# A three-part kernel (convolution mixer, attention, experts): gates and masks applied in place image by image, and batch statistics of the hidden layer from the matrix of input products

### What is the reference?

```python
x1, x2, x3, x4 = jnp.split(x, 4, axis=1)               # x: (32, 128, 32, 32)
xa1 = x1 * sigmoid(conv(relu(bn(conv(x1, pa_w1))), pa_w2))
xa2 = relu(bn(conv(x2, la_w, padding=(1, 1))))
xm = blurpool(maxpool3(x3))
gate = sigmoid(bn(xh1 + xw1 + xh2 + xw2))              # four depthwise convs of xm, (32, 32, 11, 11)
xa3 = x3 * gate[:, :, ri][:, :, :, ci]                 # gate stretched to 32 x 32
x4p, idx1 = maxpool2x2(x4)                             # first largest of each 2 x 2
xg = ga12(x4p, ...)                                    # (32, 32, 16, 16)
xa4 = maxunpool2x2(bn(xg), idx1)
x_att = concatenate([xa1, xa2, xa3, xa4], axis=1)
x = x + conv(relu(bn(conv(x_att, mlp_w1))), mlp_w2)    # mlp_w1: 128 -> 256
# attention over the tokens and a top-1 expert layer follow
```

### What does the change do?

The fourth quarter is loaded at the start straight into the last eight images' columns of `res` (free until then). VectorE compares three of the four corners with the pooled maximum, GpSimd makes 0/1 masks of them with "first largest only", and DMA puts the masks of three groups into their place (the fourth group lies there already). The third quarter is loaded into its place too. ScalarE normalises the second quarter inside the loop over the first. The gates are copied by DMA to the 32 partitions of the third quarter, widened by ScalarE and multiplied in by GpSimd, one image at a time; the unpooled values likewise to the fourth quarter's partitions, where VectorE multiplies masks with them. The statistics pass transposes each chunk (four 128 x 128 transposes), ScalarE copies it to `gx`, and TensorE accumulates the 128 x 129 matrix of products and sums; the hidden layer's means and squares come from that matrix and the weights. The diff, without declarations of semaphores and renamed waits:

```diff
+        v4 = sb("v4", [P, B * HP * HP], scope=v4_scope)
...
-        xc = cs("xc", [P, 2, 2 * HW])
+        spare = cs("spare", [P, 4 * HW])
...
+        gx = sb("gx", [P, 4, TILES // 2, C + 1], scope=gx_scope)
...
-        gc = scratch[:, 0:2 * XM * 33]
-        bn_m = scratch[:, 0:12 * CHUNKS].rearrange("p (k n) -> p k n", k=2)
+        gate_bc = p3[:, 1, 0:BG * XM * XM]
+        gate3 = spare[2 * DS:3 * DS, 0:B * XM * XM]
+        wide3 = x3[2 * DS:3 * DS, 0:2 * XM * 33].rearrange("p (k n) -> p k n", k=2)
+        gram = scratch[:, 0:C + 1]
+        prod = scratch[:, 256:256 + MLP]
...
+        def stage(n):
+            return res[:, (B - BG + 2 * n) * HW:(B - BG + 2 * n + 2) * HW]
...
-            def load_chunk(ch0, n, q):
+            def load_x4(n):
                 for g in range(G):
-                    sp.dma_start(xc[DS * g:DS * (g + 1), n % 2, :].rearrange("c (b n) -> c b n", b=2),
-                                 x[images(g, q), ch0:ch0 + DS, :].rearrange("b c n -> c b n")).then_inc(xc_ld[n % 2], 16)
-            def store_chunk(row0, n, q, done):
-                for g in range(G):
-                    b0 = BG * g + 2 * q
-                    sp.dma_start(res[row0:row0 + DS, b0 * HW:(b0 + 2) * HW],
-                                 xc[DS * g:DS * (g + 1), n % 2, :]).then_inc(done, 16)
+                    sp.dma_start(stage(n)[DS * g:DS * (g + 1), :].rearrange("c (b n) -> c b n", b=2),
+                                 x[images(g, n), 3 * DS:4 * DS, :].rearrange("b c n -> c b n")).then_inc(x4_ld[n], 16)
+            def store_masks(n):
+                for g in range(G - 1):
+                    b0 = BG * g + 2 * n
+                    sp.dma_start(res[3 * DS:4 * DS, b0 * HW:(b0 + 2) * HW], stage(n)[DS * g:DS * (g + 1), :]).then_inc(mask_st, 16)
...
-            with sp.Fori(0, BG - 1) as i:
-                sp.wait_ge(x3_free, i + 1)
-                load_x3(i + 1)
+            for n in range(2):
+                sp.wait_ge(mask_ready, n + 1)
+                store_masks(n)
+            sp.wait_ge(x3_free, 1)
+            load_x3(1)
+            for n in range(2, 4):
+                sp.wait_ge(mask_ready, n + 1)
+                store_masks(n)
+            sp.wait_ge(mask_st, 4 * (G - 1) * 16)
+            load_x1(G - 1)
+            with sp.Fori(0, BG - 2) as i:
+                sp.wait_ge(x3_free, i + 2)
+                load_x3(i + 2)
+            for g in range(G):
+                sp.dma_start(res[2 * DS:3 * DS, BG * g * HW:BG * (g + 1) * HW].rearrange("c (b n) -> c b n", b=BG),
+                             x[BG * g:BG * (g + 1), 2 * DS:3 * DS, :].rearrange("b c n -> c b n")).then_inc(part_ld, 16)
...
-            for n in range(4, 12):
-                ch0 = 64 if n < 8 else 96
-                if n == 4:
-                    sp.wait_ge(pa_full, 4 + CHUNKS)
-                elif n == 5:
-                    sp.wait_ge(xc_free, 4)
-                elif n < 10:
-                    sp.wait_ge(xa3_st, 64 * (n - 5))
-                else:
-                    sp.wait_ge(xa4_st, 64 * (n - 9))
-                load_chunk(ch0, n, n % 4)
-                if n == 5:
-                    sp.wait_ge(zero_set, 1)
-                    with sp.Fori(0, rows // 4) as i:
-                        sp.dma_start(flat[bass.ds(i, 1), :, :].rearrange("n p w -> p (n w)"), blank[:, :]).then_inc(zero_st, 16)
-                    sp.wait_ge(mr_ready, 1)
-                    sp.dma_start(mlp1[:, :], d["mlp1"]).then_inc(mlp1_ld, 16)
-                if 5 <= n <= 8:
-                    sp.wait_ge(xa3_ready, n - 4)
-                    store_chunk(64, n - 1, (n - 1) % 4, xa3_st)
-                if n >= 9:
-                    sp.wait_ge(xa4_ready, n - 8)
-                    store_chunk(96, n - 1, (n - 1) % 4, xa4_st)
-            sp.wait_ge(xa4_ready, 4)
-            store_chunk(96, 11, 3, xa4_st)
...
+            sp.wait_ge(gate_ready, 1)
+            sp.wait_ge(part_ld, X3_IN)
+            for g in range(G):
+                sp.dma_start(gate3[:, g * BG * XM * XM:(g + 1) * BG * XM * XM], gate_bc[DS * g:DS * (g + 1), :]).then_inc(part_ld, 16)
+            sp.wait_ge(v4_ready, 1)
+            sp.wait_ge(p2_full, 1)
+            sp.wait_ge(pg_full, 1 + B)
+            sp.wait_ge(zero_st, 16 * (rows // 4))
+            sp.wait_ge(part_ld, GATE3_IN)
+            for g in range(G):
+                sp.dma_start(v4[3 * DS:4 * DS, g * BG * HP * HP:(g + 1) * BG * HP * HP], x4u[DS * g:DS * (g + 1), :]).then_inc(part_ld, 16)
...
+            def normalise2(b):
+                r2 = res[DS:2 * DS, bass.ts(b, HW)]
+                nc.scalar.activation(r2, r2, ACT.Relu, bias=la_sc[DS:2 * DS, 1:2], scale=la_sc[DS:2 * DS, 0:1]).then_inc(la_norm, 1)
...
-                    nc.scalar.activation(mr[:, :], mr[:, :], ACT.Sigmoid, bias=mr_sc[:, 1:2], scale=mr_sc[:, 0:1]).then_inc(gate_ready, 1)
+                    act.wait_ge(zero_st, 16 * ((SLOTS + BLOCK) // P // 4))
+                    nc.scalar.activation(gate_bc.rearrange("p (b s) -> p s b", b=BG), mr[:, :].rearrange("p (s b) -> p s b", b=BG), ACT.Sigmoid,
+                                         bias=mr_sc[:, 1:2], scale=mr_sc[:, 0:1]).then_inc(gate_ready, 1)
...
-            def normalise2(first, images):
-                with act.Fori(0, images) as i:
-                    r2 = res[DS:2 * DS, bass.ds(i * HW + first * HW, HW)]
-                    nc.scalar.activation(r2, r2, ACT.Relu, bias=la_sc[DS:2 * DS, 1:2], scale=la_sc[DS:2 * DS, 0:1]).then_inc(la_norm, 1)
-            act.wait_ge(la_scale, 1)
-            normalise2(0, B // 2)
+            normalise2(B - 1)
+            act.wait_ge(mlp_ld, 16)
+            copy(mlp1p[:, 0, :], mlp1[:, :]).then_inc(mlp_hi, 1)
             root(3)
-            normalise2(B // 2, B // 2)
-            act.wait_ge(xa1_ready, 2 + B)
-            act.wait_ge(la_norm, B)
-            act.wait_ge(xa4_st, 64 * 4)
-            act.wait_ge(xa3_st, 64 * 4)
...
+            def widen(b, p):
+                wait_at_least(act, xa3_ready, b - 1)
+                act.sem_inc(act_chain, 1)
+                copy(wide3[:, p, :].rearrange("p (a o) -> p a o", o=3),
+                     gate3[:, bass.ds(b * XM * XM, XM * XM)].rearrange("p (a o) -> p a o", o=1).broadcast_to([DS, XM * XM, 3])).then_inc(wide3_ready, 1)
+            def tile_copies(i, p):
+                for s in range(2 * p, 2 * p + 2):
+                    act.wait_ge(gt_full, i * 4 + s + 1)
+                    act.wait_ge(gx_free, i * 4 + s + 1)
                     act.sem_inc(act_chain, 1)
-                    copy(xap[:, s, 0, :], res[:, bass.ds(i * (4 * N512) + s * N512, N512)]).then_inc(xap_hi, 1)
-            act.wait_ge(mlp2_ld, 16)
-            copy(mlp2p[:, 0, :], mlp2[:, :]).then_inc(mlp2_hi, 1)
+                    copy(gx[:, s, :, 0:C], bank(s).rearrange("p (t c) -> p t c", c=C)).then_inc(gx_ready, 1)
+            act.wait_ge(part_ld, GATE3_IN)
+            act.wait_ge(gated_ready, 1)
+            for b in range(2):
+                widen(b, b)
+            act.wait_ge(part_ld, V4_IN)
+            with act.Fori(0, B // 2 - 1) as i:
+                for p in range(2):
+                    tile_copies(i, p)
+                    widen(i * 2 + p + 2, p)
+            for p in range(2):
+                tile_copies(B // 2 - 1, p)
...
-            with pe.Fori(0, CHUNKS // 4) as i:
-                for s in range(4):
-                    if s < 3:
-                        pe.wait_ge(xap_lo, i * 3 + s + 1)
-                    for half in range(2):
-                        pe.wait_ge(ms_free, i * 8 + 2 * s + half + 1)
-                        o = bank(2 * (s % 2) + half)
-                        if s < 3:
-                            ins = hidden_half(s, half, o)
-                        else:
-                            ins = mm(o, mlp1[:, half * P:(half + 1) * P], res[:, bass.ts(i * 4 + s, N512)], start=True, stop=True)
-                        ins.then_inc(ms_full, 1)
+            def chunk_in(n, s):
+                if n % 2 == 0:
+                    pe.wait_ge(xa3_ready, n // 2 + 1)
+                    pe.wait_ge(xa4_ready, n // 2 + 1)
+                pe.wait_ge(gx_ready, n + 1)
+                for t in range(4):
+                    ins = nc.tensor.transpose(bank(s)[:, t * P:(t + 1) * P], res[:, n * N512 + t * P:n * N512 + (t + 1) * P], ident)
+                ins.then_inc(gt_full, 1)
+            def products(n, s, first=False, last=False):
+                pe.wait_ge(gx_ready, n + 5)
+                for t in range(4):
+                    ins = mm(ps[:, 4, 0:C + 1], gx[:, s, t, 0:C], gx[:, s, t, :], start=first and t == 0, stop=last and t == 3)
+                ins.then_inc(gx_free, 1)
+            pe.wait_ge(xa1_ready, 2 + B)
+            pe.wait_ge(la_norm, B)
+            pe.wait_ge(gx_ones, 1)
+            for n in range(CHUNKS + 3):
+                if n >= 3:
+                    products(n - 3, (n - 3) % 4, first=n == 3, last=n == CHUNKS + 2)
+                if n < CHUNKS:
```

(211 more changed lines are left out.)

45 lines of the change are left out of this document (17 added, 28 removed).

### Where does the old version spend its time?

How to read it: one execution, slowest core, us unless ns; L and a number is a source line. 1 busy time by engine, 2 the same in 40 slices (tenths; PEclk the granted TensorE clock), 3 DMA queues, 4 the chain that set the end, 5 groups by cost and what they waited for, 6 DMA issues and landing times. The chain is left out here.

```text
span 2757.7 us, 53360 instructions
## 1 busy us (share of the span) xinstructions
PE 2387.1 (87%) x15666; PEld 2015.2 (73%) x15666; DVE 1915.8 (69%) x4059; ACT 1208.5 (44%) x1760; POOL 1374.7 (50%) x1212
## 2 busy tenths in 40 slices
PE   3778930989996999999999999999994999999945
PEld 0222210657774999999999999999994899999944
DVE  4888986876665666667676677666763688888843
ACT  3664533347771333333333333333331566666622
POOL 1675610646672444455455554455534366676620
PEclk9888965999997999999999999999997999999965
DMA  8442817002126000000000000000000445555458
GB/s 193 119 119 54 324 42 168 7 23 76 68 76 250 10 18 13 13 18 18 18 13 13 18 18 18 12 12 14 14 12 28 142 167 167 166 166 166 140 195 292
DMA packets 89036, 234.50 MB, mean 85 GB/s; under 512 B 20769, under 2 KB 21797, under 8 KB 87904
## 3 DMA queue, kind: packets, MB, share of 16 engines
q1 hardware_dynamic: 60896, 168.09, 20.0%
q10 hardware_dynamic: 10752, 33.04, 3.6%
q0 software_dynamic: 17280, 32.32, 3.2%
HBM read 135.26 MB, written 94.93 MB: 83 GB/s over the span
## 5 line engine op out<-in xcount | busy, mean ns | idle before, releaser
L840 ACT ACTIVATE pt<-ps 128x512 f32<-128x512 f32 x512 | 299.9, 597 | 484.8 <-PE ps L919 470.8
L1941 POOL DMA_INDIRECT slots_x<-xg,sslot x256 | 254.5, 994 | 504.0 <-DVE sslot L1696 367.1
L1120 PE MATMUL ps<-va,pt 128*128 128x129 f32 x4096 | 498.0, 274 | 0.0
L1120 PEld LDWEIGHTS ps<-va,pt 128*128 128x128 f32 x4096 | 480.6, 191 | 3.5
L1966 POOL DMA_INDIRECT y_tok<-ye,ids x284 | 286.7, 1010 | 185.2 <-DVE ye L1775 82.4
L1639 DVE TENSOR_REDUCE nmax<-ps 128x1 f32<-128x1024 f32 x256 | 305.5, 1215 | 14.8 <-PE ps L1131 12.1
L917 PE MATMUL ps<-qt,xt 128*128 128x256 f32 x1024 | 296.5, 290 | 1.5 <-DVE qt L1704 1.4
L919 PE MATMUL ps<-qt,xt 128*128 128x256 f32 x1024 | 289.1, 282 | 0.0
L918 PE MATMUL ps<-qt,xt 128*128 128x256 f32 x1024 | 289.0, 282 | 0.0
L891 ACT ACTIVATE hm<-ps,wr 128x512 f32<-128x512 f32 x284 | 193.7, 690 | 168.1 <-PE ps L919 167.8
L1231 PE MATMUL ps<-w_sb,hm 128*128 128x128 f32 x2272 | 265.1, 275 | 0.0
(11 more groups left out here) (322 smaller groups left out, 5460.2 us busy)
## 6 DMA issues: line engine op xcount, KB each, us to landing
wr<-in_w_rows SPq DMA_DIRECT2D x71, 578.0 KB, 3.7
slots_x<-p SPq DMA_DIRECT2D x81, 288.0 KB, 2.2
xe<-slots_x SPq DMA_DIRECT2D x71, 288.0 KB
xin<-in_x SPq DMA_DIRECT2D x32, 512.0 KB, 3.2
y_tok<-zeros SPq DMA_DIRECT2D x64, 256.0 KB, 2.1
hm<-y_tok SPq DMA_DIRECT2D x32, 512.0 KB, 5.1
out<-ot ACTq DMA_DIRECT2D x32, 512.0 KB, 4.8
xc<-in_x SPq DMA_DIRECT2D x48, 256.0 KB, 5.6
```

The source lines that it names most:

```text
L840: nc.scalar.activation(pt[:, qq % 2, 2 * kp:2 * kp + 2, :], ps[:, 4 + kp % 2, :].rearrange("p (k n) -> p k n", k=2), ACT.Exp).then_inc(exp ...
L1120: ins = mm(ps[:, 6 + q % 2, 0:C + 1], pt[:, q // 2 % 2, k, q % 2 * P:(q % 2 + 1) * P], va[:, k, :], start=(k == 0), stop=(k == TILES - 1))
L1941: g.indirect_dma_start(slots_x, bass.IndirectOffsetOnAxis(sslot[:, k:k + 1], 0), xg[:, k, :], None, bounds_check=SLOTS - 1, oob_is_err=Fal ...
```

### How long did it take before?

| | |
|---|---|
| median of 3 runs | 2749.43 us (2747.86 to 2751.81) |
| the profiled execution's own time | 2759.56 us |
| its span | 2757.7 us |
| PE busy | 2387.1 us (87%) |
| DVE busy | 1915.8 us (69%) |
| ACT busy | 1208.5 us (44%) |
| POOL busy | 1374.7 us (50%) |
| mean granted TensorE clock | 0.924 |
| PE busy of 50 us, from 400 / 450 / 500 / 550 us | 8.62 / 12.00 / 50.00 / 40.09 us |
| DVE busy of 100 us, from 100 / 200 / 300 us | 89.68 / 91.22 / 91.21 us |

### What was expected?

The prediction took TensorE to bound the statistics pass, ending near 572 us. Terms of -11 (pass), +2.5 (small products) and +6 (masks) summed to about -3 us: 2746 us, range 2731 to 2763.

### What happened to the run time?

New time over old: 1.0044, so close to no change.

The changed kernel took 2763.66 us (median of 6 runs, 2760.25 to 2766.12), the kernel before 2751.40 us (6 runs, 2747.86 to 2753.21): ratio 1.0044, 95% interval [1.0033, 1.0054]. It is slower by 12 us. The profiled execution took 2763.79 us (span 2762.0 us). DVE is busy 1843.9 us (1915.8 before), POOL 1449.4 us (1374.7), PE 2394.3 us (2387.1).

The account below looks back on a forecast made before the run.

Parts of the forecast that it names:

- -11 for an earlier end of the statistics pass: Statistics pass: TensorE starts near 440 us, 48 us earlier, and the dearer pass ends near 572 us, 11 us earlier.
- GpSimd's gating runs from 412 to about 530 us and does not bind: Third quarter's gating beside the statistics pass: an estimated 3.5 us an image on GpSimd, without setting the pass's end.
- TensorE costs 2.0 us a chunk, 129 us for 64: Statistics pass: four products at 2 x 0.122 us and four transposes at 2 x 0.13 us make each chunk.
- 6 us for the masks at the start: Start: 28 GpSimd mask operations and twelve VectorE comparisons, with contention, put 6 us on VectorE's chain.
- Gating off VectorE's chain, values 7.7 us earlier: Before the unpooled values: about 22 us of VectorE gating leaves the chain, values ready at 431 instead of 438.7 us.
- One DMA round of 8 us and one image before TensorE starts: Between values and statistics pass: about 8 us of DMA and 1.5 us of masking, so TensorE starts near 440 us.
- Normalising the second quarter earlier is free: Loop over the first quarter: costs nothing, as it waits 38 us for VectorE before its last images.
- 2.5 us more for the small products: End of the statistics pass: the small products add 2.5 us.
- The way named as the strongest to the other side: First stage: mask work, its stores and contention delay it by 20 us instead of 6, giving 2761 us; slower had 0.30.

### Why was the prediction wrong?

The forecast was 2746 us, 3 us less than before, from -11 for an earlier end of the statistics pass, +2.5 for the small products and +6 for the mask work at the start. The kernel became 12 us slower. The main cause: VectorE's 64 multiplies of masks by values, back to back with both operands in SBUF (one of the two on-chip memories; the other, PSUM, takes TensorE's results), kept one multiply of GpSimd's gating of the third quarter, 2.1 us elsewhere, going for 35.7 us at the start of the statistics pass, so the pass began 28 us earlier, yet the hidden layer's scales were ready 8.3 us later. With the values read from PSUM (those of one image for all, so that only one copy is added), GpSimd's multiply took 2.06 us and the kernel 35 us less (ratio to the kernel before 0.9917 instead of 1.0044). The second cause is a first stage (products and statistics of the first two quarters) that ended 18.7 us later, by two costs worth 11 and 10 us of the kernel.

Step by step:

- **"GpSimd's gating runs from 412 to about 530 us and does not bind": this failed, at the largest price of all.** It began at 438.7 us: up to 428.4 us GpSimd was still gating the first quarter, and then it waited 10.3 us for ScalarE's widening, which stands in its program behind a square root that waits for VectorE until 437.7 us. It stopped after two images for 18.7 us, as the third widening follows the first chunks' copies. Its third image's multiply, started at 463.3 us, then ended at 499.0 us. Its own price, 3.1 us an image, was forecast well (3.5), but 29 images were left at 499.8 us. The prediction charged contention only at the start, and took VectorE's and GpSimd's work side by side to be free in the pass. GpSimd bound the pass instead of TensorE: from 499.8 us on TensorE follows its images.
- **"TensorE costs 2.0 us a chunk, 129 us for 64": too dear.** The eight records of four products were right, but a transpose has one record, not two, and was counted double. A chunk took 1.39 us, so 64 would take 89 us. This error hid the other one: with TensorE taken for the bound, GpSimd had room of 40 us on paper. And by luck the two errors nearly cancel in the time: from first to last matmul the pass took 135.1 us (459.8 to 594.9 us), where the forecast had 132 us (129 and 3 for a slow clock). So the number was missed mainly by the next step.
- **"6 us for the masks at the start": too small, twice, 18.7 us measured.** The first matmul was 9.4 us later. With GpSimd's 28 mask operations left out it was at 43.8 us instead of 52.2 us, and the kernel 11 us faster: nearly all of the cost was that VectorE's poolings and comparisons took 1.1 to 1.4 us instead of 0.69 us beside GpSimd. A second cost wasn't in the forecast at all: the third quarter's four 1 MB loads, issued at 208.6 us, before the second quarter's last four, kept TensorE waiting 9.1 us. Put behind the first stage, the wait was 0.2 us and the kernel 10 us faster by the ratios. Together the stage ended 18.7 us later, 12.7 us more than forecast.
- **Gating off VectorE's chain, values 7.7 us earlier: right**, 7.1 us, counted from the moments of the gate map. One DMA round of 8 us and one image before TensorE starts: right, from 450.9 us to the first matmul at 459.8 us.
- **Normalising the second quarter earlier is free: right.** From `bn_pa`'s statistics to the gate map's moments 165.3 us passed, 164.6 before, and putting the last four normalisations out of the way changed nothing (ratio 1.0040, the scales 0.5 us later).
- **2.5 us more for the small products: wrong in sign.** From the pass's last matmul to the scales it took 6.2 us before (584.6 to 590.8 us, with the last `bn_stats` and their sum) and takes 4.2 us now (594.9 to 599.1 us).
- The way named as the strongest to the other side, a first stage 20 us late and 2761 us, did happen (18.7 us; 2763.66 us measured). But its number fits only because the pass's two errors cancel: with the values read from PSUM the first stage was late all the same (15 us in that execution) and the kernel was 0.8% faster than before. The held multiply isn't alone in deciding the sign either: without the mask operations, or with the late loads, the ratio was 1.0005 and 1.0007, no slower than before within the noise; the two without the PSUM operand weren't tried together.

The Trainium skill, "SBUF — State Buffer", section "Who interferes with whom", says that a VectorE instruction with two SBUF inputs contends with a GpSimd instruction that reads SBUF, and that with at most one it doesn't, outside of its two-port modes. The trace agrees: 35.68 us against 2.06 us for the same GpSimd multiply, with the second input in SBUF and in PSUM. By that rule the 38.8 us of multiplies are added to GpSimd's chain. That moves its end in the forecast from 530 to 569 us, next to TensorE's 572 us. From GpSimd's true start, 438.7 us, 32 images at the forecast 3.5 us and these 38.8 us would end at 590 us. Its last gating did end at 590.1 us, but this match is luck: an image took 3.1 us, the row held it for 33.6 us, and 18.7 us of waiting for the third widening are in no term.

What stays open: how fast the kernel would be with GpSimd's gating started at 428.4 us, when its work on the first quarter ends, wasn't tried, nor was a kernel with every image's values in PSUM; and the two traces account for 8.3 us at the scales and not for all of the 12 us between the medians.

### What carries over to other kernels?

Before work is put side by side on VectorE and GpSimd, write down for each VectorE instruction how many inputs it takes from SBUF: with two, count its busy time as added to that of a GpSimd operation that reads SBUF. An unbroken row of 64 stopped GpSimd until its end here, and reading one operand from PSUM was worth 35 us, with the copies of all but one image's values left out. Where a ring of engines hands images round, look at the slowest start as well as the rate: an engine's program order (a widening behind a square root, or behind the first copies) put 29 us of idle time on the engine that then bound the pass; what these 29 us cost wasn't measured. When two wrong terms cancel, as here in the pass, the sum looks right: check each term against the trace, not only the total. And bulk loads that are needed only much later belong behind the small loads that feed the running stage, even when their place is free early.

### What did the runs show of the hardware?

- A row of VectorE operations (0.68 us each, one every 0.61 us, so they overlap) didn't let GpSimd in between two of them: from GpSimd's issue at 463.31 us about 55 operations passed, and its multiply ended 1.9 us after the last. That isn't so for every row: with VectorE's multiplies spaced out in pairs, a GpSimd multiply that started 0.52 us into the first was let in after it (2.10 us), and the second waited (3.18 us for the two instead of 1.29 us). What makes the difference, no run here shows. Where VectorE's operations wait for each other, at the start, both engines got slower instead: VectorE's operations took 1.1 to 1.4 us in the mean instead of 0.69 us, and GpSimd's of 128x512 took 1.0 to 1.8 us, the same operation 1.04 to 1.33 us or 1.47 to 1.79 us.
- It works the other way too: a VectorE copy with one input was held by a GpSimd multiply that had started 0.48 us earlier, two copies taking 2.59 us instead of 0.88 us. Whether the two meet changed from one profiled execution to another without an edit there, and it moved the unpooled values by 3.4 us.
- An fp32 transpose of 128x128 by TensorE takes one record and about 0.12 us, an fp32 product of 128x129 two records and 0.22 us: the four transposes at 510.31 us and the four products behind them fill 1.39 us, at a granted clock of 0.96 for 500 to 550 us.
